# A decoder layer's expert tail: one-hot matrices with the experts innermost

## The chip, the cores and the metric

The kernel runs on one core of a Trainium2 chip. The metric is device time in microseconds of one launch; lower is better.

## The reference

A pre-norm decoder layer on x of 16 x 56 x 128: self-attention, cross-attention over a context of 16 x 1500 x 96, and a feed-forward part with 8 experts in which each expert picks its own tokens. Only the last part is touched by the change:

```python
xf = x.reshape(-1, d)                       # 896 tokens, d = 128
scores = (jnp.tanh(xf @ gate_w.T) + 1.0) * 0.5
vals, idx = jax.lax.top_k(scores.T, k)      # k = 896 / 8 = 112 for each of n = 8 experts
kept_w, flat_idx = vals.T, idx.T.reshape(-1)
y = _layernorm(xf[flat_idx].reshape(k, n, d), ln_gamma, ln_beta)
h = jax.nn.gelu(jnp.einsum('knd,nfd->knf', y, fc1s) + b1s, approximate=True)   # f = 512
o = jnp.einsum('knf,ndf->knd', h, fc2s) + b2s
out = xf.at[flat_idx].add((o * kept_w[:, :, None]).reshape(k * n, d))
```

The layer adds this to its input. In the kernel xf is the layer norm of x2, and base is x2 + xf.

## The kernel before

The attention parts fill the time up to about 661 us, in a pipeline whose order on each engine is written out by hand. The tail follows, also in a fixed order on each engine, with semaphores between them. T = 896 tokens are held as TT = 8 tiles of CAP = 112 rows; NE = 8 experts, FC = 4 blocks of 128 hidden features each.

**Search.** In ROUNDS = 7 rounds VectorE counts, for every expert, the scores above a trial value (`junk`, L1447; `flag`, L1451), TensorE sums the flags (L882, L885) and VectorE moves the threshold (`thr`, L1444). TensorE and ScalarE use the gaps to turn the expert weights (`turn_weights`, L859, copies by L1000). In rounds 1 to 4 VectorE also normalises two tiles of y1 each (`f_norm`, L1406). GpSimd then multiplies y1 by gamma (L542), adds beta (L545), and splits it into 16-bit halves yhi (L548) and ylo (L550).

**Selection.** VectorE makes the masks mge (L1460) and mgt (L1461), TensorE turns the scores and the masks (L897, L905), VectorE splits the scores into v2 (L1468, L1470) and forms sel (L1476, L1478). Matmuls over sel (L911, L913, L917) count, and VectorE derives from the counts the slot of every token and expert (L1484 to L1493).

**One-hots and gather.** For each of 8 tiles j, VectorE compares iota1 with slot, one instruction for each expert: G[:, j, e, :], 112 x 112, f16 (L1497). TensorE gathers the chosen rows of yhi and ylo with G as moving operand (L930) and at once turns the eight matrices of the tile (L936), which ScalarE copies to GT. The slot weights are 64 matmuls with G as stationary and two columns of v2 as moving operand (L940). `keep_warm` is matmuls into a bank that nobody reads (L815).

**Experts.** For each e: `hidden` (L950), bias on VectorE (`add_b1`, L1514), gelu on ScalarE (L1189), `down` (L960 to L962), times the slot weight on VectorE in two 16-bit parts (L1526, L1528), `scatter` with GT (L970) into two banks. At the end VectorE adds base (`res`, L1532) in two halves, and SP stores each (L453).

Of the kernel before, what the change touches and what calls it, by code (L numbers as in the profile page):

```python
# [13 lines left out]
P = 128  # L14
# [3 lines left out]
def decoder_layer(nc, x, ctx_768, W_qkv, b_qkv, W_out, b_out, Wq, Wkv, Wproj, bproj,  # L18
# [48 lines left out]
    with ctx:  # L67
# [62 lines left out]
        b1r = sb("b1r", [NE * FC, P])  # L130

# [56 lines left out]
        G = sb("G", [CAP, TT, NE, CAP], F16)  # L188
# [32 lines left out]
        slot = sb("slot", [CAP, TT, NE])  # L221
# [11 lines left out]
        gam = sb("gam", [CAP, C])  # L233
        bet = sb("bet", [CAP, C])
# [42 lines left out]
        b2_ready = sem("b2_ready")  # L277
        f_pe, f_dve, f_act, f_pool = (sem(n) for n in ("f_pe", "f_dve", "f_act", "f_pool"))
# [99 lines left out]
        NORM_ROUNDS = [0, 2, 2, 2, 2, 0, 0]  # L378
        FLAG = [VALS + 3 * r + 2 + sum(NORM_ROUNDS[:r]) + (r == LAST) for r in range(ROUNDS)]
        NORM4 = FLAG[4] + NORM_ROUNDS[4]  # L380
# [5 lines left out]
        YG = G0 + TT + 2  # L386
        HB = [YG + 3] + [YG + 4 + 3 * e for e in range(NE - 1)]
        OLO = [YG + 6 + 3 * e for e in range(NE - 1)] + [YG + 5 + 3 * (NE - 1)]
        OUT_READY = [OLO[-1] + 1, OLO[-1] + 2]

# [8 lines left out]
        G_FULL = TOT_FULL + 1  # L399
        WSLOT = G_FULL + TT  # L400
        f = WSLOT + 1
        HID = [f] + [f + 1 if e == 1 else f + 3 * (e - 1) for e in range(1, NE)]
        DOWN = [f + 2] + [f + 1 + 3 * e for e in range(1, NE - 1)] + [f + 3 * (NE - 1)]
        SCAT = [f + 5 + 3 * e for e in range(NE - 2)] + [f + 3 * (NE - 1) + 1, f + 3 * (NE - 1) + 2]

        XFT = EARLY_GROUPS + 1
        TANH = XFT + 2
        GT0 = TANH + 1 + sum(SEARCH_GROUPS)
        GELU0 = GT0 + TT + 1

# [4 lines left out]
        def _(sp):  # L415
# [31 lines left out]
            sp.dma_start(gam[:, :], ln_gamma.partition_broadcast(CAP)).then_inc(ld_late, 16)  # L447
            sp.dma_start(bet[:, :], ln_beta.partition_broadcast(CAP)).then_inc(ld_late, 16)
            sp.dma_start(b2r[:, :, :], b2s.unsqueeze(0)).then_inc(ld_late, 16)
            o = out.rearrange("b n c -> (b n) c").rearrange("(j t) c -> t j c", t=CAP)  # L450
            for g in range(2):
                sp.wait_ge(f_dve, OUT_READY[g])
                sp.dma_start(o[:, 4 * g:4 * g + 4, :], res[:, 4 * g:4 * g + 4, :]).then_inc(stored, 16)  # L453
# [4 lines left out]
        def _(pool):  # L458
# [95 lines left out]
        def _(pe):  # L554
# [370 lines left out]
            for j in range(TT):  # L925
# [6 lines left out]
                if j >= 2:  # L932
                    pe.wait_ge(f_act, GT0 + j - 1)
# [626 lines left out]
```

## Time and profile before

| | |
|---|---|
| median of 3 runs | 766.14 us (765.95 to 767.61) |
| profiled execution | 766.8 us, span 765.1 us |
| granted TensorE clock, mean over the span | 0.958 |
| TensorE busy over the span | 726.2 us (95%) |
| VectorE, ScalarE, GpSimd busy | 587.3, 551.3, 41.7 us |
| last matmul of the scatter begins its chain piece | 758.52 us |

Times in the rows are us from the span's start. A row of the timeline has the start, the length, the engine, the line, the operation, what it writes and reads with shapes, how many instructions are merged, and in brackets the idle time of the engine ahead of it and what ended it. PE is TensorE's matmuls, PEld its weight loads, DVE VectorE, ACT ScalarE, POOL GpSimd. PEclk is the granted TensorE clock as a share of 2.4 GHz; 0.50 is 1.2 GHz.

### The profile page before, as it was taken

How to read it: one execution, taken by the hardware profiler on the slowest of the kernel's cores; microseconds unless marked ns; L12 is line 12 of the kernel's file. 1: busy time of each engine (PE TensorE's matmuls, PEld its weight loads, DVE VectorE, ACT ScalarE, POOL GpSimd, SP SyncE). 2: the span in 40 equal slices, each digit the busy share in tenths (PEclk: the TensorE clock that was granted, in tenths of full speed). 3: DMA queues.
4: the chain of work that ended last, by engine and by line, in shares of the span. 5: the costliest groups of instructions: out<-in, count | busy, mean ns of one | idle time of the engine just before them, and what ended most of it. 6: DMA issues, size and time to landing. Idle time of an engine off the chain costs nothing.

```text
span 765.1 us, 19319 instructions
## 1 busy us (share of the span) xinstructions
PE 726.2 (95%) x7812; PEld 546.4 (71%) x7812; DVE 587.3 (77%) x1223; ACT 551.3 (72%) x1124; POOL 41.7 (5%) x79
## 2 busy tenths in 40 slices
PE   7978999999999999999999999999999999997897
PEld 4844687767776777687768776877677777645596
DVE  4346889797979797979797979797979796328853
ACT  4424888888888888888888888888888879405231
POOL 3000000000000000000000000000000000022300
PEclk8556999999999999999999999999999999999999
DMA  7100062000000000000000000000000000000000
GB/s 164 69 2 31 1 175 78 32 2 31 2 32 2 31 2 32 2 32 2 31 3 32 2 32 1 32 2 32 1 2 2 2 2 2 27 5 1 1 2 25
DMA packets 9051, 18.39 MB, mean 24 GB/s; under 512 B 987, under 2 KB 4579, under 8 KB 8868
## 3 DMA queue, kind: packets, MB, share of 16 engines
q1 hardware_dynamic: 8036, 17.00, 7.2%
q8 instruction: 63, 1.03, 0.6%
q10 hardware_dynamic: 928, 0.15, 0.2%
q14 instruction: 24, 0.20, 0.1%
HBM read 16.24 MB, written 0.46 MB: 22 GB/s over the span
## 4 chain that ended last, share of the span: by engine, by line
PE 58%; DVE 19%; ACT 17%; issue 5%; POOL 0%; DVEq 0%; ACTq 0%
DVE mx L1271 8%; PE bank L661 7%; PE bank L662 6%; PE bank L663 5%; PE bank L639 5%; PE bank L680 5%; DVE plo L1285 5%; PE bank L682 4%; PE bank L681 4%; ACT phi L1088 4%; ACT prob L1086 4%; PE bank L838 3%; ACT cT L1000 2%; PE bank L591 2%; ACT kb L1043 2%
## 5 line engine op out<-in xcount | busy, mean ns | idle before, releaser
L1285 DVE TENSOR_TENSOR plo<-prob,phi 125x512 f16<-125x512 f32 (+1 forms) x384 | 236.1, 618 | 61.0 <-ACT phi L1088 58.5
L1086 ACT ACTIVATE prob<-bank 125x512 f32<-125x512 f32 (+1 forms) x384 | 210.4, 548 | 75.8 <-PE bank L663 72.7
L1271 DVE TENSOR_REDUCE mx<-bank 128x1 f32<-128x500 f32 x336 | 216.2, 671 | 3.5 <-PE bank L639 3.5
L1088 ACT ACTIVATE phi<-bank 125x512 f16<-125x512 f32 (+1 forms) x384 | 210.3, 548 | 0.0
L680 PE MATMUL bank<-cs,phi 125*128 125x97 f16 x1344 | 205.7, 207 | 0.5 <-DVE plo L1285 0.5
L682 PE MATMUL bank<-cs,plo 125*128 125x97 f16 x1344 | 204.9, 206 | 0.0
L681 PE MATMUL bank<-cs,phi 125*128 125x96 f16 x1344 | 204.3, 206 | 0.0
L681 PEld LDWEIGHTS bank<-cs,phi 125*128 125x128 f16 x1344 | 130.8, 97 | 31.7 <-issue 0.3
L680 PEld LDWEIGHTS bank<-cs,phi 125*128 125x128 f16 x1344 | 130.1, 97 | 27.7 <-DVE plo L1285 9.5
L661 PE MATMUL bank<-qhi,cT 97*125 97x512 f16 (+1 forms) x384 | 141.0, 367 | 1.0 <-ACT phi L1088 0.6
L639 PE MATMUL bank<-cT,qhi 96*128 96x500 f16 x336 | 130.2, 389 | 12.0 <-DVE mx L1271 10.5
L662 PE MATMUL bank<-qlo,cT 96*125 96x512 f16 (+1 forms) x384 | 136.5, 356 | 0.0
L663 PE MATMUL bank<-qhi,cT 96*125 96x512 f16 (+1 forms) x384 | 135.1, 352 | 0.0
L682 PEld LDWEIGHTS bank<-cs,plo 125*128 125x128 f16 x1344 | 130.9, 97 | 0.0
L663 PEld LDWEIGHTS bank<-qhi,cT 96*125 96x125 f16 x384 | 53.2, 138 | 20.8 <-issue 0.4
L639 PEld LDWEIGHTS bank<-cT,qhi 96*128 96x128 f16 x336 | 32.7, 98 | 42.5 <-issue 35.7
L662 PEld LDWEIGHTS bank<-qlo,cT 96*125 96x125 f16 x384 | 53.2, 139 | 7.8 <-issue 0.2
L661 PEld LDWEIGHTS bank<-qhi,cT 97*125 97x125 f16 x384 | 52.4, 136 | 7.2 <-ACT phi L1088 2.0
L1000 ACT ACTIVATE qhi<-bank 96x448 f16<-96x448 f32 (+1 forms) x64 | 34.4, 540 | 29.2 <-PE bank L625 16.0
L1000 ACT ACTIVATE cT<-bank 96x1000 f16<-96x1000 f16 x48 | 48.2, 1005 | 1.0 <-PE bank L615 1.0
L506 POOL TENSOR_SCALAR ve<-mv 128x1 f32<-128x1 f32 x16 | 6.0, 375 | 524.6 <-DVE mv L1203 524.6
L615 PEld LDWEIGHTS bank<-ident,cs 125*96 125x96 f16 x384 | 27.5, 131 | 7.1 <-ACT cT L1000 4.8
(233 smaller groups left out, 902.4 us busy)
## 6 DMA issues: line engine op xcount, KB each, us to landing
cf<-in_ctx SPq DMA_DIRECT2D x16, 562.5 KB
fc<-in_L_ffn_fc2s SPq DMA_DIRECT2D x1, 2048.0 KB, 18.8
wkv<-in_L_xattn_Wkv SPq DMA_DIRECT2D x1, 768.0 KB, 8.8
wq<-in_L_xattn_Wq SPq DMA_DIRECT2D x1, 512.0 KB, 4.6
wproj<-in_L_xattn_Wproj SPq DMA_DIRECT2D x1, 512.0 KB, 11.2
x1p<-x SPq DMA_DIRECT2D x2, 224.0 KB
out<-res SPq DMA_DIRECT2D x2, 224.0 KB, 2.7
xin<-in_x SPq DMA_DIRECT2D x1, 224.0 KB
```

Of the source, the lines that this page charges most:

```text
L639: pe.matmul(mx_bank(b, j)[:, 0:GW], qhi[b // 2 % 2][0:E, b % 2, t * P:(t + 1) * P], cT[b % 2][0:E, 0, k * GB:(k + 1) * GB, 0:KP], start=Tr ...
L661: pe.matmul(o, hi, qh, start=True, stop=False)
L662: pe.matmul(o, hi[0:E, :], ql, start=False, stop=False)
L663: pe.matmul(o, lo, qh[0:E, :], start=False, stop=True).then_inc(sc_full, 1)
L680: pe.matmul(o, phi[i % 3][:, rows], hi, start=(c == 0 and a == 0), stop=False, skip_group_check=True)
L681: pe.matmul(o[:, 0:E], phi[i % 3][:, rows], lo, start=False, stop=False, skip_group_check=True)
L682: ins = pe.matmul(o, plo[i % 3][:, rows], hi, start=False, stop=(c == KC - 1), skip_group_check=True)
L1000: return act.activation(o, i, ACT.Copy)
L1086: act.activation(prob[i % 3][:, 0:HW[g]], src, ACT.Exp).then_inc(prob_ready, 1)
L1088: act.activation(phi[i % 3][:, 0:HW[g]], src, ACT.Exp).then_inc(phi_ready, 1)
L1271: dve.tensor_reduce(mx[:, j // GROUPS, j % GROUPS:j % GROUPS + 1], mx_bank(b, j)[:, 0:GW], X, ALU.max).then_inc(mx_done, 1)
L1285: dve.tensor_tensor(plo[i % 3][:, 0:HW[g]], prob[i % 3][:, 0:HW[g]], phi[i % 3][:, 0:HW[g]], ALU.subtract).then_inc(plo_ready, 1)
```

## The change

- G gets the experts innermost, [CAP, TT, CAP, NE]. A new constant iotaE (iota1 repeated for 8 experts) is written once at the start of the tail, and each tile of G becomes one tensor_tensor of 112 x 896 against slot, which is now f16.
- TensorE gathers all eight tiles first. The turns follow in pairs, placed between hidden(0), hidden(1) and the slot weights; down(0) comes behind the slot weights and the last two turns behind down(0). Turns and slot weights read G[:, j, :, e] as stationary operand. ScalarE's GT copies and the first two gelus are ordered to match.
- gamma and beta are applied to the gathered rows, as [C, 1] scalars in the copies to ygT, which also reorder the columns. GpSimd's passes for gamma and beta are gone; yhi is copied by ScalarE in two halves, in search rounds 2 and 4, and GpSimd makes ylo in two halves. The norms move to rounds 0 to 3.
- 12 keep_warm matmuls ahead of the gather become 3.
- The last scatter signals after its first four tiles too, and each half of res waits only for its own half.
- Counted semaphores f_pe, f_dve, f_act, f_pool are replaced in this part by one semaphore for each kind of step (declarations and counters left out here).

```diff
@@ -128,6 +128,7 @@
 b1r = sb("b1r", [NE * FC, P])
+iotaE = sb("iotaE", [CAP, CAP, NE], F16)
@@ -185,7 +186,7 @@
 fc2T = sb("fc2T", [P, NE * FC, C])
-G = sb("G", [CAP, TT, NE, CAP], F16)
+G = sb("G", [CAP, TT, CAP, NE], F16)
 th = sb("th", [P, T])
@@ -218,7 +219,7 @@
 pb = sb("pb", [CAP, TT, NE])
-slot = sb("slot", [CAP, TT, NE])
+slot = sb("slot", [CAP, TT, NE], F16)
 GT = sb("GT", [CAP, NE, TT, CAP], F16)
@@ -230,8 +231,8 @@
 x1p = sb("x1p", [CAP, TT, C])
-gam = sb("gam", [CAP, C])
-bet = sb("bet", [CAP, C])
+gam = sb("gam", [C, 1])
+bet = sb("bet", [C, 1])
 b2r = sb("b2r", [1, NE, C])
@@ -375,19 +381,14 @@
-NORM_ROUNDS = [0, 2, 2, 2, 2, 0, 0]
+NORM_ROUNDS = [2, 2, 2, 2, 0, 0, 0]
 FLAG = [VALS + 3 * r + 2 + sum(NORM_ROUNDS[:r]) + (r == LAST) for r in range(ROUNDS)]
-NORM4 = FLAG[4] + NORM_ROUNDS[4]
+NORM4 = [FLAG[1] + 2, FLAG[3] + 2]
@@ -444,12 +435,12 @@
         sp.dma_start(x1p[h * N:(h + 1) * N, :, :], x1[h * SLOT:h * SLOT + N, :, :]).then_inc(ld_late, 16)
-    sp.dma_start(gam[:, :], ln_gamma.partition_broadcast(CAP)).then_inc(ld_late, 16)
-    sp.dma_start(bet[:, :], ln_beta.partition_broadcast(CAP)).then_inc(ld_late, 16)
+    sp.dma_start(gam[:, :], ln_gamma.rearrange("(c a) -> c a", a=1)).then_inc(ld_late, 16)
+    sp.dma_start(bet[:, :], ln_beta.rearrange("(c a) -> c a", a=1)).then_inc(ld_late, 16)
     sp.dma_start(b2r[:, :, :], b2s.unsqueeze(0)).then_inc(ld_late, 16)
     o = out.rearrange("b n c -> (b n) c").rearrange("(j t) c -> t j c", t=CAP)
     for g in range(2):
-        sp.wait_ge(f_dve, OUT_READY[g])
+        sp.wait_ge(res_ready, g + 1)
         sp.dma_start(o[:, 4 * g:4 * g + 4, :], res[:, 4 * g:4 * g + 4, :]).then_inc(stored, 16)
@@ -537,17 +528,10 @@
     f_rstd(5, AGGR4, slice(0, TT))
-    pool.wait_ge(f_dve, NORM4)
-    pool.wait_ge(ld_late, LD_LATE)
-    pool.tensor_tensor(y1[:, :, :], y1[:, :, :], gam[:, :].unsqueeze(1).to_broadcast([CAP, TT, C]),
-                       ALU.mult).then_inc(f_pool, 1)
-    pool.wait_ge(f_pool, 7)
-    pool.tensor_tensor(y1[:, :, :], y1[:, :, :], bet[:, :].unsqueeze(1).to_broadcast([CAP, TT, C]),
-                       ALU.add).then_inc(f_pool, 1)
-    pool.wait_ge(f_pool, 8)
-    pool.tensor_copy(yhi[:, :, :], y1[:, :, :]).then_inc(f_pool, 1)
-    pool.wait_ge(f_pool, 9)
-    pool.tensor_tensor(ylo[:, :, :], y1[:, :, :], yhi[:, :, :], ALU.subtract).then_inc(f_pool, 1)
+    for g in range(2):
+        t = slice(4 * g, 4 * g + 4)
+        pool.wait_ge(yhi_ready, g + 1)
+        pool.tensor_tensor(ylo[:, t, :], y1[:, t, :], yhi[:, t, :], ALU.subtract).then_inc(ylo_ready, 1)
@@ -918,68 +902,83 @@
-    keep_warm(bank[5], 12)
-    pe.wait_ge(f_pool, 10)
-    pe.wait_ge(f_dve, V2)
-    pe.wait_ge(f_act, GT0)
-    for j in range(TT):
-        pe.wait_ge(f_dve, G0 + j)
-        gj = G[:, j, :, :].rearrange("p e s -> p (e s)")
-        for g in range(2):
-            for part, w in enumerate((yhi, ylo)):
-                pe.matmul(bank[3 + g][:, 0:HALF], w[:, j, :], gj[:, g * HALF:(g + 1) * HALF],
-                          start=(j == 0 and part == 0), stop=(j == TT - 1 and part == 1))
-        if j >= 2:
-            pe.wait_ge(f_act, GT0 + j - 1)
+    def turn_one_hot(j):
+        wait(pe, gt_ready, j - 1)
         m16 = bank[1 + j % 2][:, :].bitcast(F16).rearrange("p (e k) -> p e k", k=P)
         for e in range(NE):
-            ins = pe.transpose(m16[0:CAP, e, 0:CAP], G[:, j, e, :], ident16[0:CAP, 0:CAP])
-        done(ins)
-    for j in range(TT):
-        for e in range(NE):
-            ins = pe.matmul(bank[0][0:CAP, P + 2 * e:P + 2 * e + 2], G[:, j, e, :], v2[:, j, e, :],
-                            start=(j == 0 and e == 0), stop=(j == TT - 1), skip_group_check=True)
-    done(ins)
+            ins = pe.transpose(m16[0:CAP, e, 0:CAP], G[:, j, :, e], ident16[0:CAP, 0:CAP])
+        ins.then_inc(gt_full, 1)
+    def slot_weights():
+        for j in range(TT):
+            for e in range(NE):
+                ins = pe.matmul(bank[0][0:CAP, P + 2 * e:P + 2 * e + 2], G[:, j, :, e], v2[:, j, e, :],
+                                start=(j == 0 and e == 0), stop=(j == TT - 1), skip_group_check=True)
+        ins.then_inc(wslot_full, 1)
     def hidden(e):
         if e == 0:
-            pe.wait_ge(f_dve, YG)
-        if e >= 2:
-            pe.wait_ge(f_dve, HB[e - 2])
+            pe.wait_ge(yg_ready, 2)
+        wait(pe, hb_ready, e - 1)
         for a in range(FC):
             ins = pe.matmul(bank[5 + e % 2][:, a * CAP:(a + 1) * CAP], fc1T[:, FC * e + a, :],
                             ygT[:, e, :], start=True, stop=True)
-        done(ins)
+        ins.then_inc(hid_full, 1)
     def down(e):
-        pe.wait_ge(f_act, GELU0 + e)
-        if e >= 1:
-            pe.wait_ge(f_dve, OLO[e - 1])
+        pe.wait_ge(gelu_ready, e + 1)
+        wait(pe, olo_ready, e)
         o = bank[7][0:CAP, 0:C]
         for a in range(FC):
             pe.matmul(o, hg[e % 2][:, a, :], fc2T[:, FC * e + a, :], start=(a == 0), stop=False)
         pe.matmul(o, ones16[0:1, :], b2h[:, e, :], start=False, stop=False)
-        done(pe.matmul(o, ones16[0:1, :], b2l[:, e, :], start=False, stop=True))
+        pe.matmul(o, ones16[0:1, :], b2l[:, e, :], start=False, stop=True).then_inc(down_full, 1)
     def scatter(e):
-        pe.wait_ge(f_dve, OLO[e])
+        pe.wait_ge(olo_ready, e + 1)
         if e == 0:
-            pe.wait_ge(f_act, GT0 + TT)
+            pe.wait_ge(gt_ready, TT)
         for j in range(TT):
             for part, w in enumerate((ohi, olo)):
                 ins = pe.matmul(bank[1 + j // 4][0:CAP, (j % 4) * C:(j % 4 + 1) * C], GT[:, e, j, :],
                                 w[e % 2][:, :], start=(e == 0 and j % 4 == 0 and part == 0),
                                 stop=(e == NE - 1 and part == 1), skip_group_check=True)
-        done(ins)
+            if e == NE - 1 and j == TT // 2 - 1:
+                ins.then_inc(scat_full, 1)
+        ins.then_inc(scat_full, 1)
+    keep_warm(bank[5], 3)
+    pe.wait_ge(yhi_ready, 2)
+    pe.wait_ge(ylo_ready, 2)
+    pe.wait_ge(f_dve, V2)
+    for j in range(TT):
+        pe.wait_ge(f_dve, G0 + j)
+        gj = G[:, j, :, :].rearrange("p s e -> p (s e)")
+        for part, w in enumerate((yhi, ylo)):
+            for g in range(2):
+                ins = pe.matmul(bank[3 + g][:, 0:HALF], w[:, j, :], gj[:, g * HALF:(g + 1) * HALF],
+                                start=(j == 0 and part == 0), stop=(j == TT - 1 and part == 1))
+    ins.then_inc(gathered, 1)
+    pe.wait_ge(f_act, TANH + 1 + sum(SEARCH_GROUPS))
+    turn_one_hot(0)
+    turn_one_hot(1)
+    hidden(0)
+    turn_one_hot(2)
+    turn_one_hot(3)
+    hidden(1)
+    turn_one_hot(4)
+    turn_one_hot(5)
+    slot_weights()
     pe.wait_ge(b2_ready, 2)
-    hidden(0)
-    for e in range(NE):
+    down(0)
+    turn_one_hot(6)
+    turn_one_hot(7)
+    for e in range(1, NE):
         if e + 1 < NE:
             hidden(e + 1)
         down(e)
-        if e >= 1:
-            scatter(e - 1)
+        scatter(e - 1)
     scatter(NE - 1)
@@ -1178,15 +1177,31 @@
             g += 1
-    for j in range(TT):
-        act.wait_ge(f_pe, G_FULL + j)
+        if r in (2, 4):
+            t = slice(2 * r - 4, 2 * r)
+            act.wait_ge(f_dve, NORM4[r // 2 - 1])
+            copy(yhi[:, t, :], y1[:, t, :]).then_inc(yhi_ready, 1)
+    def take_one_hot(j):
+        act.wait_ge(gt_full, j + 1)
         m16 = bank[1 + j % 2][:, :].bitcast(F16).rearrange("p (e k) -> p e k", k=P)
-        done(copy(GT[:, :, j, :], m16[0:CAP, :, 0:CAP]))
-    for e in range(NE):
-        act.wait_ge(f_dve, HB[e])
-        if e >= 2:
-            act.wait_ge(f_pe, DOWN[e - 2])
-        done(act.activation(hg[e % 2][:, :, :], hb[e % 2][:, :, :], ACT.Gelu_apprx_tanh))
+        copy(GT[:, :, j, :], m16[0:CAP, :, 0:CAP]).then_inc(gt_ready, 1)
+    def gelu(e):
+        act.wait_ge(hb_ready, e + 1)
+        wait(act, down_full, e - 1)
+        act.activation(hg[e % 2][:, :, :], hb[e % 2][:, :, :], ACT.Gelu_apprx_tanh).then_inc(gelu_ready, 1)
+    take_one_hot(0)
+    take_one_hot(1)
+    gelu(0)
+    take_one_hot(2)
+    take_one_hot(3)
+    gelu(1)
+    for j in range(4, TT):
+        take_one_hot(j)
+    for e in range(2, NE):
+        gelu(e)
@@ -1408,6 +1423,7 @@
     dve.wait_ge(oT_ready, 2 * B)
+    dve.tensor_copy(iotaE[:, :, :], bc(iota1[:, :], [CAP, CAP, NE], 2)).then_inc(iota_ready, 1)
     for g in range(2):
@@ -1492,46 +1508,48 @@
     settle()
+    dve.wait_ge(iota_ready, 1)
     for j in range(TT):
-        for e in range(NE):
-            ins = dve.tensor_scalar(G[:, j, e, :], iota1[:, :], slot[:, j, e:e + 1], None, ALU.is_equal)
-        done(ins, G0 + j)
+        done(dve.tensor_tensor(G[:, j, :, :], iotaE[:, :, :], bc(slot[:, j, :], [CAP, CAP, NE], 1), ALU.is_equal),
+             G0 + j)
     done(dve.tensor_tensor(base[:, :, :], x2[:, :, :], xf[:, :, :], ALU.add))
-    dve.wait_ge(f_pe, G_FULL + TT - 1)
+    dve.wait_ge(gathered, 1)
     for g in range(2):
-        done(dve.tensor_copy(ygT[:, 4 * g:4 * g + 4, :],
-                             bank[3 + g][:, 0:HALF].rearrange("p (e s) -> p e s", s=CAP)), YG if g else None)
-    dve.wait_ge(f_pe, WSLOT)
-    done(dve.tensor_copy(w2s[:, :, :], bank[0][0:CAP, P:P + 2 * NE].rearrange("p (e k) -> p e k", k=2)))
-    settle()
-    done(dve.tensor_tensor(wslot[:, :], w2s[:, :, 0], w2s[:, :, 1], ALU.add))
+        dve.tensor_scalar(ygT[:, :, g * CAP // 2:(g + 1) * CAP // 2],
+                          bank[3 + g][:, 0:HALF].rearrange("p (s e) -> p e s", e=NE), gam[:, 0:1], bet[:, 0:1],
+                          ALU.mult, ALU.add).then_inc(yg_ready, 1)
     def add_b1(e):
-        dve.wait_ge(f_pe, HID[e])
-        if e >= 2:
-            dve.wait_ge(f_act, GELU0 + e - 2)
-        done(dve.tensor_tensor(hb[e % 2][:, :, :], bank[5 + e % 2][:, 0:HALF].rearrange("p (f s) -> p f s", s=CAP),
-                               bc(b1T[:, e, :], [P, FC, CAP], 2), ALU.add), HB[e])
+        dve.wait_ge(hid_full, e + 1)
+        wait(dve, gelu_ready, e - 1)
+        dve.tensor_tensor(hb[e % 2][:, :, :], bank[5 + e % 2][:, 0:HALF].rearrange("p (f s) -> p f s", s=CAP),
+                          bc(b1T[:, e, :], [P, FC, CAP], 2), ALU.add).then_inc(hb_ready, 1)
     settle()
     add_b1(0)
+    add_b1(1)
+    dve.wait_ge(wslot_full, 1)
+    dve.tensor_copy(w2s[:, :, :], bank[0][0:CAP, P:P + 2 * NE].rearrange("p (e k) -> p e k", k=2)).then_inc(
+        w2s_ready, 1)
+    dve.wait_ge(w2s_ready, 1)
+    dve.tensor_tensor(wslot[:, :], w2s[:, :, 0], w2s[:, :, 1], ALU.add).then_inc(wslot_ready, 1)
+    dve.wait_ge(wslot_ready, 1)
     for e in range(NE):
-        if e + 1 < NE:
+        if 1 <= e < NE - 1:
             add_b1(e + 1)
-        dve.wait_ge(f_pe, DOWN[e])
-        if e >= 2:
-            dve.wait_ge(f_pe, SCAT[e - 2])
+        dve.wait_ge(down_full, e + 1)
+        wait(dve, scat_full, e - 1)
         o = bank[7][0:CAP, 0:C]
-        done(dve.tensor_scalar(ohi[e % 2][:, :], o, wslot[:, e:e + 1], None, ALU.mult))
-        settle()
-        done(dve.scalar_tensor_tensor(olo[e % 2][:, :], o, wslot[:, e:e + 1], ohi[e % 2][:, :],
-                                      ALU.mult, ALU.subtract), OLO[e])
-    dve.wait_ge(f_pe, SCAT[NE - 1])
+        dve.tensor_scalar(ohi[e % 2][:, :], o, wslot[:, e:e + 1], None, ALU.mult).then_inc(ohi_ready, 1)
+        dve.wait_ge(ohi_ready, e + 1)
+        dve.scalar_tensor_tensor(olo[e % 2][:, :], o, wslot[:, e:e + 1], ohi[e % 2][:, :],
+                                 ALU.mult, ALU.subtract).then_inc(olo_ready, 1)
     for g in range(2):
-        done(dve.tensor_tensor(res[:, 4 * g:4 * g + 4, :],
-                               bank[1 + g][0:CAP, :].rearrange("p (a k) -> p a k", k=P),
-                               base[:, 4 * g:4 * g + 4, :], ALU.add), OUT_READY[g])
+        dve.wait_ge(scat_full, NE + g)
+        dve.tensor_tensor(res[:, 4 * g:4 * g + 4, :],
+                          bank[1 + g][0:CAP, :].rearrange("p (a k) -> p a k", k=P),
+                          base[:, 4 * g:4 * g + 4, :], ALU.add).then_inc(res_ready, 1)
```

## Rows read from the trace of the kernel before

**Rows 1.** Chain of waits, 690 to 766: start us, length us, what.
```profile
716.40 0.26 PE bank L911
...
717.39 3.52 PE bank L815 x12
...
722.23 0.76 PE bank L930 x4
...
722.99 0.41 PE bank L936 x8
...
730.66 3.26 PE bank L940 x64
...
733.92 2.73 PE bank L950 x16
...
736.64 1.69 PE bank L960 x8
...
738.58 1.08 PE bank L950 x8
...
741.87 0.93 PE bank L950 x8
...
742.80 0.88 PE bank L960 x8
...
758.52 1.95 PE bank L970 x32
```

**Rows 2.** Timeline around the selection, all engines: start, us, what, idle before.
```profile
712.54 0.61 PE L905 MATMUL bank<-ident,mge 128*112 128x128 f16 x8
...
713.12 2.39 POOL L550 TENSOR_TENSOR ylo<-y,yhi 112x1024 f16<-112x1024 f32 x1
...
713.57 0.65 PE L905 MATMUL bank<-ident,mgt 128*112 128x128 f16 x8 [0.42 <-DVE mgt L1461]
...
713.75 1.81 DVE L1468 CAST v<-vn 112x64 f16<-112x64 f32 x1
...
714.06 0.98 PE L815 MATMUL bank<-Mhi 128*96 128x384 f16 x5
...
719.03 10.23 DVE L1497 TENSOR_SCALAR G<-iota,slot 112x112 f16<-112x112 f16 x64
```

**Rows 3.** Windows: busy us of PE, PEld, DVE, ACT, POOL, then PEclk, DMA share, GB/s.
```profile
717.70:721.10 3.40, 3.40 (x13) 1.87 (x12) 3.23 (x20) 0.00 (x0) 0.00 (x0) 0.50 0.01 2
...
730.70:733.90 3.20, 3.20 (x64) 3.20 (x63) 1.15 (x2) 2.19 (x2) 0.00 (x0) 1.00 0.00 0
...
734.80:738.20 3.40, 3.40 (x17) 3.26 (x16) 1.25 (x2) 1.15 (x2) 0.00 (x0) 0.51 0.00 0
```

**Rows 4.** Timelines of VectorE ahead of yT, and of ScalarE in the search.
```profile
674.25 0.69 DVE L1414 TENSOR_SCALAR yT<-bank,bpr 128x448 f32<-128x448 f32 x1 [12.46 <-PE bank L838]
...
707.05 0.60 ACT L1000 ACTIVATE fc2T<-bank 128x512 f32<-128x512 f32 x1 [1.05 <-PE bank L859]
```

**Rows 5.** Timelines: fp32 weight loads in the search, and base.
```profile
699.93 0.86 PEld L859 LDWEIGHTS bank<-ident,fc 128*128 128x128 f32 x8
...
729.18 1.21 DVE L1499 TENSOR_TENSOR base<-x,xf 112x1024 f32<-112x1024 f32 x1
```

**Rows 6.** Timeline behind the gather, ScalarE and VectorE.
```profile
730.69 0.92 ACT L1000 ACTIVATE GT<-bank 112x896 f16<-112x896 f16 x1 [0.35 <-PE bank L936]
...
730.69 1.16 DVE L1503 COPY ygT<-bank 128x448 f32<-128x448 f32 x2 [0.30 <-PE bank L936]
...
731.63 1.28 ACT L1189 ACT_TABLE_LOAD   x1
...
735.70 0.58 ACT L1189 ACTIVATE hg<-hb 128x448 f32<-128x448 f32 x1 [2.79 <-DVE hb L1514]
```

**Rows 7.** Timeline of VectorE at the end.
```profile
760.49 1.29 DVE L1532 TENSOR_TENSOR res<-bank,base 112x512 f32<-112x512 f32 x2 [1.19 <-PE bank L970]
```

More of the change, by code:

```diff
@@ L277, in decoder_layer @@
         b2_ready = sem("b2_ready")
+        iota_ready, yhi_ready, ylo_ready, gathered, yg_ready, gt_full, gt_ready = (sem(n) for n in (
+            "iota_ready", "yhi_ready", "ylo_ready", "gathered", "yg_ready", "gt_full", "gt_ready"))
+        wslot_full, w2s_ready, wslot_ready = (sem(n) for n in ("wslot_full", "w2s_ready", "wslot_ready"))
+        hid_full, hb_ready, gelu_ready, down_full, ohi_ready, olo_ready, scat_full, res_ready = (sem(n) for n in (
+            "hid_full", "hb_ready", "gelu_ready", "down_full", "ohi_ready", "olo_ready", "scat_full", "res_ready"))
         f_pe, f_dve, f_act, f_pool = (sem(n) for n in ("f_pe", "f_dve", "f_act", "f_pool"))
@@ L385, in decoder_layer @@
         G0 = SEL + 8
[L386 to L389, printed above, removed]
         EARLY_GROUPS = 5
@@ L398, in decoder_layer @@
         TOT_FULL = MASK_FULL + 3
[L399 to L404, printed above, removed]
         XFT = EARLY_GROUPS + 1
         TANH = XFT + 2
-        GT0 = TANH + 1 + sum(SEARCH_GROUPS)
-        GELU0 = GT0 + TT + 1
         blk = ctx.enter_context(nc.Block())
```

## The prediction

> **What bounds the kernel now.** I read the chain of waits over the last 75 us first, because every edit lies behind the attention loop. From the end of the selection on, nearly every piece of it is TensorE: a block of padding matmuls, eight rounds of gather (L930) and turn (L936), the slot weights (L940), then hidden (L950), down (L960) and scatter (L970) for eight experts, to the last matmul at 758.52 + 1.95 = 760.47 [rows 1]. So an edit ahead of 720.91 is worth what TensorE starts earlier, and one behind it what it takes off or puts on TensorE's own stream. The timeline around the selection comes next: there VectorE leads, and the reader is to see whom it waits for [rows 2]. Last, the granted clock by stretches: twice the engine streams without a gap at a grant of one half, that is 1.2 GHz [rows 3].
>
> From hidden of the third expert (738.58) to 760.47 the order and the instructions are the same before and after, 21.89 us. The sum therefore has four terms: when the gather starts, how long TensorE takes from there to that point, what the clock does, and the stores.
>
> **Selection: GpSimd leaves it.** The cast of v2 (v, L1468), 64 elements a row, took 1.81 us and ended at 715.56, 0.05 after GpSimd's ylo (713.12 + 2.39 = 715.51). TensorE's transposes of mgt stood 0.42 waiting for VectorE ahead of 713.57 [rows 2]. I read both as VectorE held until a GpSimd instruction ends. After the change GpSimd has two halves of ylo, some 1.2 us each, behind yhi copies on ScalarE in search rounds 2 and 4; two of the four GpSimd passes (gamma, beta) are gone and the third is ScalarE's. A yhi half costs what the 128x512 copy at 707.05 costs, 0.60, and goes into a gap that is 1.05 long there [rows 4]; the weight copies queued behind it wait for their own transposes anyway. Both ylo halves are then over before mge. If one met a norm of round 3 instead, it would cost its 1.2 once; the norms keep their count (four rounds, one earlier), so nothing else moves.
>
> What is late next: TensorE. The mge transposes start at 712.54 as before; mgt's follow after the 0.49 that lay between mgt's start and the padding's (714.06 - 713.57), at 713.03; five padding matmuls at 713.52. Their 0.98 in the row, less the 0.16 by which such groups overlap (713.57 + 0.65 against 714.06), ends at 714.34. VectorE can be no later than mgt's transposes, 713.68, plus the 0.84 from v's end to the first matmul over sel (716.40 less 715.56): 714.52. I take 714.4 for the first matmul over sel, against 716.40 [rows 1, 2]: **-2.0**, bounds -1.9 to -2.06.
>
> **One-hots.** G started 2.63 after that matmul (719.03 against 716.40) [rows 1, 2], now at 717.03. Eight 16-bit tensor_tensors of 896 columns replace 64 small instructions that took 10.23 together, 1.28 a tile [rows 2]. The nearest row is base, fp32, 1024 columns, 1.21 us: 1.06 for 896 at that rate, 0.53 if halved [rows 5]. I take 0.53: G's f16 rows follow each other every 0.16 us for 112 columns, of which base's rate alone would be 0.13, so f16 must go faster than base. The first tile is there at about 717.6 and the gather starts at 717.7, against the padding's end at 717.39 + 3.52 = 720.91 [rows 1]: **-3.2**, the 2.0 included. A tile's gather is 0.76 [rows 1], longer than 0.53, so VectorE no longer paces it. The Trainium skill ("VectorE: DVE Perf Modes", the tier table) states a doubled rate for 16-bit tensor_tensor out of SBUF; no run here shows one, and by it the sum stays as it is.
>
> iotaE, one copy of 896 columns, sits where VectorE idles 12.46 us ahead of yT [rows 4]; uncovered it would cost no more than base's 1.21. The gamma and beta loads keep their places on SP's queue and carry less; they land as far ahead of their user as now. The norm scale rides on the ygT copies: two PSUM passes as before, 1.16 [rows 6].
>
> **TensorE from the gather to the third hidden.** Before: 738.58 - 720.91 = 17.67. Its parts at full clock: gather 8 x 0.76 = 6.08, turns 8 x 0.41 = 3.28, slot weights 3.26, hidden twice 0.93, down 0.88 + 0.25 = 1.13 (738.58 less 736.64 less 1.69 gives the 0.25): 15.61. Of the 2.06 left, 0.87 (2.73 against 1.86) and 0.81 (1.69 against 0.88) are the low clock, 0.38 waits for G [rows 1].
>
> After: the same instructions, but the stationary operand G[:, j, :, e] of 64 turns and 64 slot weights has its elements 16 bytes apart. No row shows such a load. Lower bound: a contiguous 112-column f16 load, 0.41 / 8 = 0.051 [rows 1]. Upper: the fp32 loads of L859, whose columns are 4 bytes apart, 0.86 / 8 = 0.107 for 128 columns, 0.094 for 112 [rows 5]. I take 0.094: the two rows say that twice the bytes between columns cost about twice the time, and 16 bytes are further on that side than 4. That is 128 x 0.043 = **+5.5**. The Trainium skill ("Advanced Engine Details and Errata", SBUF Cachelines) says that SBUF has 16-byte lines, that two hits on a line are needed to hide the access, and that a new line for each element costs extra. By it these loads, one element a line, can't go at the contiguous rate; no run here has shown it yet.
>
> Waits, stepped through at a turn of 0.75 and slot weights of 6.0 (64 x 0.094): gather to 723.8; turns 0 and 1 to 725.3, over which ygT (to 725.0) is hidden; hidden 0 to 726.2; turns 2, 3 to 727.7; hidden 1 to 728.6. ScalarE meanwhile: two GT copies of 0.92 to 726.4, the table load of 1.28, which now stands between GT copies, to 727.7, the first gelu to 728.3, GT copies 2 and 3 to 729.2 and 730.15 [rows 6]. Turns 4 and 5 need those two, so TensorE waits 0.56 and 0.2. Then slot weights to 736.9, down 0 to 738.0, turns 6 and 7, hidden 2 at 739.5. Against 738.58: **+0.95** for start and block together.
>
> **Clock.** During the slot weights (730.70 to 733.90, matmuls of two columns) the grant was 1.00; from 734.80 to 738.20 it was 0.51 though hidden and down streamed [rows 3]. It cost the 0.87 + 0.81 = 1.7 above. The new order has the same low-column stretch, about twice as long, with streaming work behind it; I put down the same loss again, **+1.7**, against none (0) and a second such stretch (3.4).
>
> **Stores.** Both res sums waited for the last scatter; two took 1.29 [rows 7]. The first now waits for half of it: half of 1.95 / 2, **-0.49**; the second follows on VectorE without a gap.
>
> **Sum:** 0.95 + 1.7 - 0.49 = +2.2. The profiled execution took 766.8 (span 765.1, 1.7 around it), 0.7 over the median 766.14; the four times average 766.6, and 766.6 + 2.2 = **768.8**. The low clock may fall a little earlier or later and the load price by 0.01 either way (1.3 us): 767.3 to 770.4.
>
> **Rivals.** (1) *Strided weight loads cost nothing extra* (the other side). Then turns are 0.41 and slot weights 3.26: turn 0, 1 to 724.6, a wait to 725.0 for ygT, hidden 1 to 727.7, turn 4 waits 1.2 and turn 5 0.5 for GT copies, hidden 2 at 735.45, -3.1; with the clock +1.7 and stores -0.49, -1.9: 764.7. Without a low stretch 763.0, with two 766.4. For it: in these rows the load's time overlaps the matmul before. It decides from a load under 0.071, where -1.9 and +2.2 meet. (2) *The gather itself falls to 1.2 GHz.* Between 717.70 and 721.10 the grant was 0.50 [rows 3], behind a wait and narrow matmuls, and twelve padding matmuls took it (3.52 for 12) [rows 1]; the new kernel has three, then idles to 717.7. If it falls again, the gather pays 1.7: 770.5. Against it: the wait ahead of sel is gone. (3) *One-hots at 1.06 a tile*, base's rate: the eighth is there at 725.5, base after it holds ygT until 726.7, hidden 0 moves from 725.3 to 727.9: 771.3.
>
> That GpSimd's part doesn't do what I say (mge, mgt slow by themselves) would take some 0.5 off the 2.0 and changes no sign.
>
> **Chances.** Forecast 0.45, rival 1 0.38, rival 2 0.10, rival 3 0.07. The range 763.8 to 771.2 leaves out the luckiest end of rival 1 and the tails of 2 and 3. A measurement tells 0.2%, 1.5 us (below 764.6, above 767.7), from no change. Faster: 0.22 of rival 1. Same: 0.14 of rival 1, 0.06 of the forecast's low end, 0.03 of the others. Slower: 0.39, 0.02, 0.08, 0.06: 0.55.
>
> **What would show it.** v's cast at some 0.2 us and no GpSimd work behind mge; first matmul over sel 2.0 sooner; G instructions near 0.6; the spacing of slot-weight matmuls, 0.051 or 0.094, is the main test, its block 3.3 or 6.0 long; idle TensorE ahead of turns 4 and 5, with a table load between GT copies; grant 0.5 behind the slot weights; first res before the last scatter ends. I am wrong if the loads stay at 0.051, or if the clock stays up throughout.

## The result and the profile after

| | before | after |
|---|---|---|
| median, side by side on one chip | 766.47 us (765.95 to 767.61, 4 runs) | 786.19 us (783.64 to 787.88, 4 runs) |
| profiled execution, span | 765.1 us | 781.9 us (its time 783.64) |
| mean granted clock | 0.958 | 0.945 |

The change makes the kernel slower: ratio 1.0248, 95% interval 1.0228 to 1.0269. The direction was forecast, the size was not: 768.8, range 763.8 to 771.2. Ratios and intervals leave out a run over 1.5% above the fastest of its kernel: here two alone, 774.11 and 774.15, both of the kernel that spreads the slot weights.

The chain of waits after, from the first one-hot on (start us, length us, what; lines are those of the changed kernel: G L1513, gather L960, turns L910, hidden L925, slot weights L916, down L934, scatter L944, res L1550), answers to [rows 1]:

```profile
716.22 0.64 DVE G L1513
...
716.99 6.21 PE bank L960 x32
723.21 3.16 PE bank L910 x16
726.36 1.44 PE bank L925 x8
727.80 3.19 PE bank L910 x16
730.99 1.80 PE bank L925 x8
732.79 3.19 PE bank L910 x16
735.97 13.14 PE bank L916 x64
749.11 1.89 PE bank L934 x8
...
751.39 3.48 PE bank L910 x16
754.87 1.80 PE bank L925 x8
...
775.87 1.50 PE bank L944 x24
...
777.39 0.69 DVE res L1550
```

No wait stands between 716.99 and 777.37: TensorE works throughout. Sixteen turns take 3.16 where [rows 1] have 0.41 for eight, and the 64 slot weights 13.14 where they took 3.26. That is 0.198 and 0.205 us an instruction instead of 0.051. The weight loads themselves, in the view of the tile G (line, engine, operation, count; then ns min/median/max, first and last start):

```profile
L910 PEld LDWEIGHTS bank<-ident,G x64: 278/303/303, 722.9 to 754.4; 112*112 112x112 f16 x64
L916 PEld LDWEIGHTS bank<-v,G x64: 303/303/303, 735.7 to 748.7; 112*112 112x112 f16 x64
...
L1513 DVE TENSOR_TENSOR G<-iotaE,slot x8: 618/619/624, 716.2 to 720.0; 112x896 f16<-112x896 f16 x8
```

The same loads in the kernel before:

```profile
L936 PEld LDWEIGHTS bank<-ident,G x64: 130/132/132, 721.5 to 730.4; 112*112 112x112 f16 x64
...
L940 PEld LDWEIGHTS bank<-v,G x64: 132/132/132, 730.4 to 733.7; 112*112 112x112 f16 x64
```

The clock, by windows (us from and to, then length, busy us of PE, PEld, DVE, ACT, POOL, then the granted clock, DMA share, GB/s), answers to [rows 3]:

```profile
717.00:723.20 6.20, 6.20 (x34) 3.37 (x34) 4.73 (x8) 0.00 (x0) 0.00 (x0) 1.00 0.00 0
723.20:726.40 3.20, 3.20 (x19) 3.20 (x18) 1.40 (x2) 0.92 (x1) 0.00 (x0) 1.00 0.00 0
...
727.80:731.00 3.20, 3.20 (x17) 3.20 (x17) 0.62 (x1) 2.31 (x3) 0.00 (x0) 0.50 0.00 0
...
736.00:749.10 13.10, 13.10 (x65) 13.10 (x66) 0.00 (x0) 0.92 (x1) 0.00 (x0) 0.50 0.00 0
```

The turns at a grant of 1.00 (723.2 to 726.4) and at 0.50 (727.8 to 731.0) take the same 3.2 us for sixteen: the price of these loads does not follow the granted clock here.

The sum, in spans: start of the gather 716.99 - 720.91 = -3.92. From there to the third hidden 754.87 - 716.99 = 37.88 against 17.67, +20.21, of which the turns are 13.02 - 3.28 = +9.74, the slot weights +9.88, the low clock +0.85, and the gather itself -0.25 (6.21 against 6.08 and the 0.38 of waits). Behind it the low clock, +1.06. The first half of res starts behind 24 of the last 32 matmuls, 1.50 instead of 1.95, -0.45. Together +16.9; the spans differ by 16.8. The other runs of the changed kernel reach 787.88; the two longest have a mean grant of 0.938 against 0.945 here. Which stretch that was in was not profiled.

### The profile page after: what moved, and what is told of

Its sections match the earlier page's. It is cut to its first block, busy times and chain, and to the rows that moved or that the text cites. A ratio compares the mean times of both kernels' runs of the same rounds, so it can differ in the third digit from the quotient of the medians.

```text
span 781.9 us, 19246 instructions
## 1 busy us (share of the span) xinstructions
PE 743.4 (95%) x7803; PEld 564.7 (72%) x7803; DVE 579.8 (74%) x1168; ACT 552.0 (71%) x1126; POOL 35.5 (5%) x77
## 4 chain that ended last, share of the span: by engine, by line
PE 60%; DVE 18%; ACT 16%; issue 5%; POOL 0%; DVEq 0%; ACTq 0%
DVE mx L1286 8%; PE bank L645 6%; PE bank L646 5%; PE bank L647 5%; PE bank L623 5%; DVE plo L1300 5%; PE bank L664 5%; PE bank L666 4%; PE bank L665 4%; ACT phi L1087 4%; ACT prob L1085 4%; PE bank L822 3%; ACT cT L999 2%; PE bank L575 2%; ACT kb L1042 2%
## 5 line engine op out<-in xcount | busy, mean ns | idle before, releaser
L599 PE MATMUL bank<-ident,cs 125*96 125x125 f16 x384 | 31.3, 227 | 0.0
## 6 DMA issues: line engine op xcount, KB each, us to landing
fc<-in_L_ffn_fc2s SPq DMA_DIRECT2D x1, 2048.0 KB, 18.8
```

## The experiments

Theories: **the loads** (a stationary operand with 16 bytes between columns costs TensorE 0.205 instead of 0.051, 128 x 0.154 = 19.7 us) against **the order** (gather first, turns between the hiddens, GT copies late) and **the clock**. All ratios are to the kernel before, run beside on the same chip.

**What a strided load costs.** The kernel before, with groups of 32 matmuls on operands of every step appended behind the last result; nothing of the computation is left out.

```diff
+for _ in range(4):
+    keep_warm(bank[5], 10)
+    for i in range(8):   # step s = 1, 2, 3, 4, 5, 6, 8, 16, 32; also 128 columns, fp32, and as moving operand
+        pe.matmul(bank[0][0:CAP, 0:2], Gf[:, 0:111 * s + 1:s], v2[:, 0, 0, :], start=True, stop=True)
```

> The kernel before, with a probe behind its last result: groups of 32 matmuls of two columns whose stationary operand is read from G at a step of 1, 2, 3, 4, 5, 6, 8, 16 or 32 f16 elements, further groups with 128 columns, with fp32 columns and with the step on the moving operand; padding matmuls stand between bursts of 8. In the changed kernel a load at a step of 8 elements (16 bytes) took 0.205 us, against 0.051 at step 1. Theory lines: the price is set by how many columns fall into one 16-byte stretch; steps of 1 to 4 elements (two or more columns a stretch) stay near 0.051, steps of 8 and more are all at 0.205, 5 and 6 lie between. Theory bytes: the price grows with the bytes between columns, 0.051 at 2 bytes, about 0.094 at 4, 0.14 at 8, 0.205 at 16, and more at 32 and 64. Theory packed: any step but one costs 0.205 alike. Lines and packed expect no growth from 8 to 32 elements. In fp32 lines expects steps of 1 and 2 elements alike and 4 (16 bytes) slow; bytes expects each doubling dearer.

By lines, TensorE only (line, operation, shapes, count; then busy us, mean ns; idle before). In this order: f16 step 16, 8, 4, 2, then 128 columns at step 8 and 1, then fp32 step 8, 4, 2, 1, then f16 as moving operand at step 8 and 2:

```profile
L1018 PE MATMUL bank<-v,G 112*112 112x2 f16 x32 | 6.7, 330 | 0.0
L1014 PE MATMUL bank<-v,G 112*112 112x2 f16 x32 | 6.6, 327 | 0.0
...
L1002 PE MATMUL bank<-v,G 112*112 112x2 f16 x32 | 3.6, 233 | 0.0
...
L994 PE MATMUL bank<-v,G 112*112 112x2 f16 x32 | 2.2, 189 | 0.0
...
L1030 PE MATMUL bank<-v,G 112*128 112x2 f16 x32 | 2.4, 196 | 0.0
...
L1026 PE MATMUL bank<-v,G 112*128 112x2 f16 x32 | 1.4, 164 | 0.0
...
L1046 PE MATMUL bank<-wslot,xf 112*112 112x2 f32 x64 | 13.3, 338 | 0.0
L1042 PE MATMUL bank<-wslot,xf 112*112 112x2 f32 x64 | 13.2, 336 | 0.0
...
L1038 PE MATMUL bank<-wslot,xf 112*112 112x2 f32 x64 | 6.9, 238 | 0.0
...
L1034 PE MATMUL bank<-wslot,xf 112*112 112x2 f32 x64 | 6.6, 233 | 0.0
...
L1062 PE MATMUL bank<-G,ident 112*112 112x112 f16 x32 | 7.0, 376 | 0.0
...
L1054 PE MATMUL bank<-G,ident 112*112 112x112 f16 x32 | 2.3, 213 | 0.0
```

The f16 price is flat up to step 2 (2.1 for 32 at step 1, 2.2 at 2), grows through 4 (3.6) to 8 (6.6) and then stays (6.7 at 16, 6.1 at 32). fp32 stands still up to 8 bytes (6.6 for 64 at step 1, 6.9 at 2), doubles at 16 (13.2) and stays. Both saturate at 16 bytes between columns, at about 0.206 for 112 columns, 1.84 ns a column. One reading fits these rows of 112 columns, step 32 excepted, which is a little cheaper: each stretch of 16 bytes (a line) that is touched costs about 1.83 ns, and the load takes the longer of that and its contiguous time. The theory called lines, by which two f16 columns a line would be free, falls in that part: that is step 4, and it costs more (twice the contiguous price in the kernel with fours below). The theory called bytes falls at steps 16 and 32, the one called packed at step 2.

The Trainium skill ("Advanced Engine Details and Errata", SBUF Cachelines) has lines of 16 bytes, and asks for at least two hits on a line. The flat end from 16 bytes on agrees; so does fp32 with two columns a line (6.9 against 6.6). For f16 the measurement decides: two columns a line took 0.103, twice the contiguous price, and four were needed (the kernels with fours and with pairs below).

**The stride in the kernel: one, two or four experts innermost.** The changed kernel, with only QE experts innermost and the others outside; nothing else is changed.

```diff
-G = sb("G", [CAP, TT, CAP, NE], F16)
+G = sb("G", [CAP, TT, NE // QE, CAP, QE], F16)     # QE = 1, 2, 4
-... G[:, j, :, e]
+... G[:, j, e // QE, :, e % QE]
```

> The changed kernel with one edit: G lies with the experts outermost again, [CAP, TT, NE, CAP], so that turns and slot weights load contiguous columns; the one-hots are still one tensor_tensor for each tile, which now reads slot with step 0 inside. My theory (the loads alone cost the 20 us): loads at 0.051, slot weights 3.3 us instead of 13.1; the time falls by 128 x 0.154 = 19.7 and some 2 of low clock, less up to 3 if the one-hots go at one element a step (1.0 a tile): 764 to 768. Rival (the new order costs it: GT copies, the table load, the low clock): the time stays above 775, with waits in place of the loads.

> The changed kernel with G in pairs of experts, [CAP, TT, 4, CAP, 2]: columns 4 bytes apart, one-hots as the changed kernel makes them (0.54 a tile). Theory lines: loads at 0.051, time 763 to 766. Theory bytes: loads at about 0.094, 128 x 0.043 = 5.5 more: 768 to 771. Theory packed: as the changed kernel, 783 to 788.

> The changed kernel with G in fours of experts, [CAP, TT, 2, CAP, 4]: columns 8 bytes apart. Theory lines: loads at 0.051, two columns in each 16 bytes, time 763 to 766. Theory bytes: loads at about 0.14, 128 x 0.09 = 11.5 more: 775 to 779. Theory packed: 783 to 788.

| innermost | bytes between columns | 64 slot weights | one-hot tile | median (runs) | ratio, 95% |
|---|---|---|---|---|---|
| 1 | 2 | 3.56 us | 1.08 us | 768.35 (10) | 1.0016 (1.0006 to 1.0025) |
| 2 | 4 | 3.32 | 0.62 | 766.44 (10) | 0.9999 (0.9982 to 1.0015) |
| 4 | 8 | 6.62 | 0.62 | 771.69 (4) | 1.0066 (1.0049 to 1.0084) |
| 8 (the change) | 16 | 13.14 | 0.62 | 786.19 (4) | 1.0248 (1.0228 to 1.0269) |

With pairs the loads are back at 0.052 and the one-hots keep their 0.62: the 19.7 us are gone, and all the rest of the change, taken together, is worth nothing (0.9999). With one expert innermost the one-hots take 1.08 a tile and the gather is held to 7.85 us. The expected times were met less well than the loads: 768.35 is just above 764 to 768, 766.44 above the 763 to 766 of theory lines, and 771.69 lies between lines (763 to 766) and bytes (775 to 779).

Where the time of the rest goes shows in the chain of the kernel with pairs (L961 gather, L911 turns, L1000 GT copies, L1194 table load and gelu, L917 slot weights, L935 down, L926 hidden):

```profile
718.21 6.21 PE bank L961 x32
...
724.88 1.72 ACT GT L1000 x2
...
726.62 1.28 ACT L1194
...
727.91 0.58 ACT hg L1194
728.49 1.62 ACT GT L1000 x2
...
730.15 0.63 PE bank L911 x8
730.78 3.32 PE bank L917 x64
734.10 1.35 PE bank L935 x8
...
735.83 1.67 PE bank L911 x16
737.51 1.80 PE bank L926 x8
```

From 724.88 to 730.11 ScalarE sets the pace: copies, the table load of 1.28, a gelu, copies. Then TensorE runs at the low grant from just behind the slot weights to 741.4.

**One part alone.** The kernel before with only the layout, and the kernel before with only GpSimd's relief.

```diff
 # layout alone
-G = sb("G", [CAP, TT, NE, CAP], F16)
+G = sb("G", [CAP, TT, CAP, NE], F16)   # with iotaE, eight tensor_tensors, ygT reordered; order as before
 # relief alone
-pool: y1 * gamma, + beta, yhi, ylo
+ygT copies apply gamma, beta; ScalarE copies yhi in halves; pool: ylo in halves; NORM_ROUNDS = [2, 2, 2, 2, 0, 0, 0]
```

> The kernel before with one part of the change alone: experts innermost (iotaE, eight tensor_tensors, the loads G[:, j, :, e] 16 bytes apart, ygT put in order by its copies). Order, GpSimd's passes, padding and stores as before. Theory A, the loads carry the whole loss: 128 loads at 0.205 instead of 0.051 put +19.7 on TensorE's own stream, the 0.38 of waits for G goes, the low clock behind the longer slot weights may cost some 2 us more: 785 to 788. Theory B, the new order (gather first, turns between the hiddens, GT waits) carries part of the loss: here it is gone, and the time comes out clearly below the changed kernel, 776 to 782.

> The kernel before with GpSimd's relief alone: gamma and beta on the copies to ygT, yhi by ScalarE in halves, ylo in halves, norms in rounds 0 to 3; one-hots, order and twelve padding matmuls as before. Theory A, TensorE is held up by the selection: the first matmul over sel comes 2.0 sooner as in the changed kernel, and all behind it with it: about 765.1, ratio 0.997 to 0.998. Theory B, the start of the gather is set by something else (padding, G): less than 0.5 us, ratio 0.999 to 1.000.

Layout alone: 785.07 (4 runs), ratio 1.0240 (1.0218 to 1.0263), against the whole change's 1.0248. The loads carry the loss without the new order. In the chain of its profiled run the 64 slot weights (L942) are again 13.14, and the gather (L932), standing between slow turns (L938), falls to the low grant after its third tile:

```profile
724.70 0.76 PE bank L932 x4
...
727.00 1.49 PE bank L932 x4
...
742.03 13.14 PE bank L942 x64
```

Five tiles at 1.49 instead of 0.76 are 3.65 us which the changed kernel did not pay in its profiled run. But this is the longest of the four runs (789.08, mean grant 0.940); the other three took 783.42 to 785.82 at 0.951 to 0.956. That gathering first protects the gather from the slow turns is therefore not shown.

Relief alone: 765.66 (11 runs), ratio 0.9980 (0.9971 to 0.9988). That is 1.8 us less than the 767.46 beside it by the medians and 1.5 by the ratio, where 2.0 had been expected: theory A, a little short. In its profile most tiles of the gather take 0.85 or 0.86 instead of 0.76, as they wait for the one-hots, which still come every 1.28 us.

**The order of before, with pairs.** Gather and turn tile by tile, then the slot weights, hidden(0) and so on; the GT copies ahead of the gelus. Run twice, on two chips.

```diff
-gather all; turn 0, 1; hidden(0); turn 2, 3; hidden(1); turn 4, 5; slot_weights(); down(0); turn 6, 7
+for j in range(TT): gather(j); turn_one_hot(j)
+slot_weights(); hidden(0)
```

> The changed kernel with pairs of experts innermost (loads 4 bytes apart, at the contiguous price) and the order of before: gather and turn tile by tile, then all slot weights, hidden(0) and so on; GT copies 0 to 7 ahead of the gelus; three padding matmuls. Theory A, the new order costs waits for GT copies in the kernel with pairs (some 2 us) and a second low-clock stretch (0.4 to 1.7): they go, and the time is 763.5 to 765 against 766.4 with pairs in the new order. Theory B, the new order hides ScalarE's work and is worth what it was made for: the time is 767 or more.

> The kernel with pairs in the order of before, unchanged, once more beside the last one. The first time gave 763.55 in 5 runs. Theory A, that was its time: 762 to 764.5 in all runs. Theory B, its gather also falls to a grant of one half in some runs, which five did not show: some runs at 767 or more.

763.55 (5 runs), ratio 0.9948 (0.9936 to 0.9960); again 763.87 (8 runs), 0.9968 (0.9955 to 0.9981). Once the loads are cheap the new order costs some 2.6 to 2.9 us against the old one by the medians (766.44 less 763.87 and 763.55; the kernel before stood at 767.11, 766.96 and 767.46 beside them), 2.4 to 3.9 by the ratios. Which part of the order costs it was not separated. The first time lay in theory A's range; of the second eight runs three (765.79 to 765.92) are above its 764.5, none at theory B's 767. In the first of the two profiles the 64 slot weights took 3.32 and the low grant followed them for 3.4 us (0.51 from 731.2 to 734.6), as in [rows 3]; in the second it began inside them and they took 3.98.

**Spreading the slot weights over the gather.** A tile's eight slot weights behind its eight turns, once for all tiles and once with those of the last four held back (three tiles' behind the gather, one's behind hidden(1)).

```diff
 turn_one_hot(j)
+slot_weights(j)        # spread; in the second kernel only for j < 4
```

> The same as the order of before with pairs, but the eight slot-weight matmuls of a tile stand right behind the tile's eight turns, so that no long stretch of two-column matmuls is left ahead of hidden(0). Theory A, the low grant behind the slot weights comes from that stretch: hidden and down of the first experts run at the full grant, 1.7 us less than with the slot weights in one block: 761.5 to 763.5. Theory B, the low grant comes from whatever narrow matmuls there are, turns included, or from something else: it stays or moves into the gather itself (6 us of streaming at half rate costs up to 6): 764 to 769.

> The kernel with pairs and the slot weights spread over the tiles, but those of the last four tiles held back: three tiles' (24 loads, 1.14 us) go behind the gather, where TensorE waited 0.7 for ygT, the last tile's behind hidden(1), where it waited 0.5 for the first gelu. Theory A, the waits are filled and the grant stays up: 0.8 to 1.2 less than with all of them spread, 761 to 762. Theory B, 24 two-column matmuls and eight turns in a row are enough for the low grant to come back behind them: the gain is lost again, 762.5 to 764.

Spread: 763.07 (762.09 to 774.15, 12 runs), ratio 0.9956 (0.9931 to 0.9980). In its profiled run the grant is 1.00 from 717 to 737, and TensorE waits instead for ygT (1.41 on the chain) and for the first bias and gelu (0.64, 0.58); three of its runs took 773 to 774, beyond both theories (761.5 to 763.5, 764 to 769). Held: 764.65 (760.62 to 769.89, 12 runs), ratio 0.9971 (0.9943 to 0.9999); six runs at 760.6 to 762.1, as theory A had it, six at 767.2 to 769.9, more than theory B's 764. A profile of the second group, by windows (TensorE alone, granted clock behind the count), names the place:

```profile
717.00:719.00 2.00, 1.73 (x21) 1.00 0.00 0
719.00:731.00 12.00, 12.00 (x76) 0.50 0.01 1
```

Here the gather itself runs at 1.2 GHz, as rival 2 had it, though in another order, with turns and slot weights between its pieces. Of the long runs of the kernel with all of them spread there is no profile, so their cause was not shown. Filling the waits seems to help (760.6 against 762.1 at best, on two chips), but the clock makes the mean no better.

**One-hots of 128 slots.** The changed kernel with 16 empty slots more, so that turns and slot weights load 128 columns with the same 16 bytes between them.

```diff
-G = sb("G", [CAP, TT, CAP, NE], F16)
+G = sb("G", [CAP, TT, P, NE], F16)       # iotaE likewise; the gather streams 112 slots as before
```

> The changed kernel with one-hots of 128 slots instead of 112 (slots 113 to 128 match no token), so that turns and slot weights load 128 columns with the same 16 bytes between them; the gather still streams 112 slots. Theory A, the price goes by the lines a load touches: 128 lines instead of 112, 0.234 us each, 128 x 0.029 = 3.7 us slower than the changed kernel, about 790. Theory B, what the probes showed: a load of all 128 columns at this stride costs 0.06 instead of 0.205: 128 x 0.145 = 18.6 us less, the low grant as in the kernel with pairs: 766 to 769.

767.24 (10 runs), ratio 1.0003 (0.9994 to 1.0012): 18.95 us less than the change by the medians, 18.8 by the ratios, though each load fetches more. Theory A (a price by lines, about 790) falls, theory B (766 to 769) holds. In its tile view the loads are half as long as at 112 columns:

```profile
L910 PEld LDWEIGHTS bank<-ident,G x64: 142/152/168, 723.9 to 738.1; 112*128 112x128 f16 x64
...
L916 PEld LDWEIGHTS bank<-v,G x64: 150/164/164, 730.5 to 734.3; 112*128 112x128 f16 x64
```

The 64 slot weights took 3.80 instead of 13.14, 0.059 each. So the price by lines holds for 112 columns and not for 128. The Trainium skill ("TensorE: Matmul & The Clock Gate", Weight-path perf modes) says that a weight load has a fast form which is on when it has 128 weights and its type is not fp32, and that this form reads four chunks of 32 columns, packed or strided. The rows agree in both places: in the appended groups 128 columns took 1.4 / 32 = 0.044 contiguous and 2.4 / 32 = 0.075 strided, 112 columns 0.066 and 0.206; in the kernels the strided ones took 0.059 and 0.205. That it is this form at work no row names.

**Slot weights in two pieces.** The order of before with pairs; tiles 0 to 3 behind the gather, over the copies to ygT, tiles 4 to 7 behind hidden(1), over the wait for the first gelu.

```diff
-slot_weights(); hidden(0); hidden(1); down(0)
+slot_weights(0 to 3); hidden(0); hidden(1); slot_weights(4 to 7); down(0)
```

> The kernel with pairs in the order of before, its slot weights cut in two: tiles 0 to 3 (32 loads, 1.66 us) behind the gather, over the copies to ygT, and tiles 4 to 7 behind hidden(1), over the wait for the first gelu. No slot weights stand between the pieces of the gather, which took a grant of one half in half of the runs of the kernel that held four tiles back. Theory A, the low grant needs a long run of narrow matmuls: none is left, the gather stays at 1.00 as with the slot weights in one block, and the 1.7 of that block's loss goes: 761 to 762.5 in all runs. Theory B, turns and slot weights between streaming pieces bring it about however they are cut: 763 to 768, or two groups of times.

760.84 (760.25 to 761.80, 5 runs), ratio 0.9922 (0.9910 to 0.9935): the best kernel of the study, 6.1 us below before and 25 below the change. By windows, TensorE alone:

```profile
719.00:727.50 8.50, 8.50 (x104) 1.00 0.01 2
...
730.00:732.00 2.00, 2.00 (x34) 1.00 0.00 0
732.00:734.00 2.00, 2.00 (x15) 0.75 0.00 0
734.00:736.00 2.00, 2.00 (x11) 0.50 0.00 0
```

The gather and both first hiddens run at 1.00. A low stretch is left all the same, behind the second piece (hidden 1.54, down 1.71 in the chain, 0.61 + 0.83 more than 0.93 and 0.88), so theory A's "the 1.7 goes" did not come true in this profile, though the runs lie in or just below its 761 to 762.5; theory B's range (763 to 768) was missed. By the medians 3.0 us are gained over the same kernel in one block, run beside it. In the profiles the stretch from the gather's start to the third hidden is 15.91 us, against 17.51 and 19.10 with one block; the low grant behind it takes some 1.4 back.

## Why the prediction was wrong

**The step that failed: the price of the strided load**, "I take 0.094", with the fp32 loads as upper bound and +5.5 as its term. It measured 0.205 on slot weights and 0.198 to 0.218 on turns: +19.6. The fp32 row was no upper bound, and the two rows don't say that twice the bytes between columns cost twice the time: both are contiguous loads, of two types. The columns of the fp32 row are 4 bytes apart, four to a line, and the appended groups show that there fp32 pays only its contiguous price (6.6 for 64); its 0.094 says nothing about one column to a line, where fp32 itself takes 0.206. "16 bytes are further on that side than 4" was written, and then no price was set on it. The rule of the lines was weighed and gave the sign; taken as one line a column against four, it would have asked for a bound well above 0.094. With 0.205 the sum of the prediction would have been 768.8 + 128 x 0.111 = 783.0, beside the 783.64 of the profiled run. That it comes so close is partly luck: the clock took 1.9 more than was put down, the waits and the start of the gather 0.76 and 0.72 less, and the median is 786.19. The sign had been forecast with a chance of 0.55.

**The clock**, "+1.7": 3.8 in the profiled run, 0.51 + 0.87 + 0.87 for the first three hiddens and 1.15 + 0.40 for two downs. The grant fell in hidden(0), behind sixteen slow turns and not behind the slot weights, and came back at about 757; behind the start of the third hidden, where the sum had left 21.89 unchanged, this makes 1.06, as the kernel before lost 0.2 there too. With pairs it began behind the slot weights, as forecast.

**Waits ahead of turns 4 and 5**, 0.76: none, because the turns had become slower than ScalarE's copies. The table load stood between GT copies, at 727.34, as stepped through. In the kernel with pairs, where turns cost 0.052, ScalarE sets the pace there as in rival 1.

**Start of the gather**, -3.2: -3.92, of which 0.63 is that the search itself began sooner in this run. Its first count, from the chains before and after:

```profile
696.58 1.17 DVE junk L1447 x2
```

```profile
695.95 1.17 DVE junk L1463 x2
```

Over all the profiles here this start lies between 695.65 and 697.29, so nothing shows the 0.63 to be the change's. From there to the first matmul over sel it is 17.85 instead of 19.82, 1.97 less where 2.0 was forecast, and to the gather 3.29 less where 3.2 was. GpSimd's two halves of ylo end at 705.26 and 709.00, and VectorE behind them is released:

```profile
710.36 0.69 DVE L1476 TENSOR_SCALAR mge<-vals,low 128x896 f16<-128x896 f32 x1
...
712.35 0.20 DVE L1484 CAST v<-vn 112x64 f16<-112x64 f32 x1
```

The cast took 1.81 before [rows 2]. The kernel with the relief alone has the same 17.85 (from 696.85 to 714.70), the one with the layout alone 19.83 (from 696.78 to 716.61): it is the relief that gives the 2.0.

**One-hots**, 0.53 at the doubled rate: 0.62 long, 0.54 apart (eight from 716.22 to 720.0). Rival 3 needed base's rate; it fell here, and came with one expert innermost (1.08 a tile). **Gather at 1.2 GHz**, rival 2: not in the profiled run (6.21 at 1.00), but seen in kernels with turns between the gather's pieces, the layout alone and the held one. **Stores**, -0.49: 24 of 32 matmuls on the chain, -0.45.

**Rival 1** was false of this change and near the truth for its twin with pairs, where ScalarE held TensorE up as stepped through and one low stretch up to 741.4 cost 3.3, what rival 1 had put down for two. That its 766.4 meets the 766.44 so closely is luck: the runs go from 763.84 to 770.36.

## What to carry to other kernels

Before a stationary or moving operand is laid out for another engine's sake, count how many of its columns lie in 16 bytes; here, with 112 columns, four f16 columns a line were free, two cost double, one four times, and TensorE paid it 128 times on the path that set the end. With 128 columns most of the loss was gone. A nearest row bounds a price only if it stresses the same resource: the fp32 loads were slow for another reason. A layout halfway (pairs) kept VectorE's gain and TensorE's rate, and only then did the order of the work show, which was worse than the old one.

## What the runs showed of the hardware that was not expected

- A 16-byte stride costs 0.205 for 112 f16 columns and 0.059 to 0.075 for 128: filling up the operand made the 128 loads cheaper by some 128 x 0.146 = 18.7 us.
- The strided price is the same at a grant of 1.00 and of 0.50 (3.16 and 3.19 for sixteen turns; the appended fp32 bursts at step 4, 3.14 and 3.08 on the chain), while contiguous turns went from 0.42 to 0.75 for eight when the grant fell (the held kernel).
- The moving operand pays likewise: 2.3 for 32 at step 2, 3.9 at step 4, 7.0 at step 8.
- The same kernel can fall into two groups of times (held: 760.6 to 762.1 at a mean grant of 0.961 to 0.963, 767.2 to 769.9 at 0.948 to 0.953). In the profile of the slower group the gather runs at 0.50; the faster group was not profiled, and what decides between them was not found.
